# A selective-scan kernel: the order of dt and its product with u, and who multiplies by B

**Trace summary.** The page is one execution under the profiler, slowest core; times in us unless marked ns, Lnnn a source line. Parts: engine busy times, 40 slices in busy tenths (PEclk is TensorE's granted clock), DMA queues, the critical chain, the costliest instruction groups (busy, mean ns, idle before and its releaser), DMA issues. The chain is left out here.

```text
span 1893.8 us, 26675 instructions
## 1 busy us (share of the span) xinstructions
PE 1448.6 (76%) x7872; PEld 992.5 (52%) x7873; DVE 1197.2 (63%) x1279; ACT 943.8 (50%) x1835; POOL 1193.9 (63%) x740
## 2 busy tenths in 40 slices
PE   7677767777754799999946777767767671999993
PEld 4333333333323699999834334334333241999991
DVE  2688888888867222222243888888888946444443
ACT  5777787787842111111135777887887730111112
POOL 0689999999970344444201999999999921445530
PEclk9888888888877799999968878888888875999995
DMA  2776776776638011101043776776676662111114
GB/s 100 167 161 143 156 164 142 157 163 151 152 103 352 28 37 38 37 33 39 26 131 78 165 163 143 159 165 139 161 164 145 134 253 71 44 44 50 48 38 158
DMA packets 76249, 227.32 MB, mean 120 GB/s; under 512 B 11952, under 2 KB 27696, under 8 KB 66736
## 3 DMA queue, kind: packets, MB, share of 16 engines
q1 hardware_dynamic: 67952, 204.27, 43.5%
q0 software_dynamic: 8256, 22.56, 3.6%
HBM read 187.78 MB, written 38.99 MB: 120 GB/s over the span
## 5 line engine op out<-in xcount | busy, mean ns | idle before, releaser
L628 DVE TENSOR_TENSOR_SCAN L_h<-ps,L_h 128x770 f32<-128x770 f32 x384 | 654.2, 1746 | 53.1 <-ACT ps L517 52.8
L695 POOL TENSOR_TENSOR L_h<-L_h,L_cbq 128x1536 f32<-128x1536 f32 x192 | 607.5, 3176 | 52.7 <-DVE L_h L628 52.6
L517 ACT ACTIVATE ps<-L_dwq,L_negA 128x384 f32<-128x384 f32 x768 | 413.4, 574 | 123.4 <-DVE L_h L628 110.5
L381 PE MATMUL ps<-L_h,same 128*32 128x384 f32 x1536 | 217.1, 590 | 222.9 <-POOL L_h L695 222.9
L704 POOL TENSOR_TENSOR L_h<-L_dwq,L_cbq 128x1536 f32<-128x1536 f32 x96 | 331.4, 3452 | 32.7 <-DMA L_cbq<-cb_rows 32.7
L615 DVE TENSOR_TENSOR L_h<-L_dwq,ps 128x1536 f32<-128x1536 f32 x96 | 167.2, 1742 | 50.0 <-DMA L_dwq<-dw_rows 44.0
L381 PEld LDWEIGHTS ps<-L_h,same 128*32 128x32 f32 x1536 | 40.3, 116 | 300.0 <-POOL L_h L695 264.1
L1157 ACT ACTIVATE L0e_hT<-ps 128x512 f32<-128x512 f32 x86 | 51.4, 597 | 266.9 <-PE ps L1124 266.9
L1174 DVE COPY Xn<-L_w 128x2048 f32 x86 | 107.4, 1250 | 116.5 <-PE ps L1124 108.6
L1124 PE MATMUL ps<-L0e_xT,Xn 128*128 128x128 f32 x1376 | 159.3, 277 | 2.8 <-DVE Xn L1174 2.8
L1124 PEld LDWEIGHTS ps<-L0e_xT,Xn 128*128 128x128 f32 x1376 | 159.0, 194 | 4.3 <-issue 3.2
(11 more groups left out here) (282 smaller groups left out, 2171.0 us busy)
## 6 DMA issues: line engine op xcount, KB each, us to landing
L_dwq<-dw_rows SPq DMA_DIRECT2D x192, 384.0 KB, 6.5
L_cbq<-cb_rows SPq DMA_DIRECT2D x192, 288.0 KB, 10.6
dw_rows<-L_dw SPq DMA_DIRECT2D x48, 384.0 KB, 2.3
L_w<-in_up SPq DMA_DIRECT2D x16, 1024.0 KB, 11.8
L_w<-in_down SPq DMA_DIRECT2D x8, 1024.0 KB, 26.6
tok_rows<-Xn SPq DMA_DIRECT2D x6, 768.0 KB, 11.8
L0s_got<-results SPq DMA_DIRECT2D x18, 256.0 KB, 2.9
L1s_got<-results SPq DMA_DIRECT2D x18, 256.0 KB, 3.5
```

Of the source, the lines that this page charges most:

```text
L381: mm = nc.tensor.matmul(y_ps[g * QW:(g + 1) * QW, :], same[:, 0:QW], hc[:, (k % 2) * Q + g, :], start=False, stop=(k == Q - 1))
L517: nc.scalar.activation(da(c), dwq[:, r, c % Q, 0, :], ACT.Exp, scale=negA[:, 0, c:c + 1]).then_inc(sem["da"], 1)
L628: nc.vector.tensor_tensor_scan(h_pair(r, j), da_pair(j), h_pair(r, j), 0.0, ALU.mult, ALU.add).then_inc(sem["scan"], 1)
L695: nc.gpsimd.tensor_tensor(hc[:, at:at + Q, :], driven(r, k), spread(cbq[:, r, k, :]), ALU.mult).then_inc(sem["hc"], 1)
```

**Starting point.**

| what | value |
|---|---|
| time, median of 3 runs | 1899.12 us (1897.02 to 1899.79) |
| the profiled execution's own time / its span | 1895.75 us / 1893.8 us |
| TensorE matmul, busy | 1448.6 us (76%) |
| VectorE, busy | 1197.2 us (63%) |
| ScalarE, busy | 943.8 us (50%) |
| GpSimd, busy | 1193.9 us (63%) |
| stretch 350 to 450 us (Mamba, layer 0): GpSimd, VectorE, ScalarE, TensorE busy | 95.6, 87.5, 79.8, 75.0 of 100 us |
| granted TensorE clock in that stretch | 0.84 of full speed |

**Reference program.**

```python
u = silu(causal_conv4(x @ in_proj_u) + conv_b)
dt, B, C = split(u @ x_proj.T, [4, 16, 16])
dt = softplus(dt @ dt_proj.T + dt_b)
def step(h, (dt_t, B_t, C_t, u_t)):
    h = exp(dt_t * A) * h + (dt_t * u_t) * B_t     # 128 x 16 states
    return h, sum_n(h * C_t)
y = (scan(step) + u * D) * silu(z)
out = y @ out_proj.T
```

**Modification.** Four things. On TensorE `add_relu` and `add_log` of tile t+2 come ahead of `sum_y(t, r, 1)` instead of behind it. On VectorE `times_u` of the next tile comes ahead of scan 0 instead of behind it. TensorE spreads B a third time, for group 2, in each tile, ahead of `skip`. VectorE multiplies the first row of group 2 by it, between scans 2 and 3, and GpSimd's product of group 2 has three rows instead of four, so that VectorE makes nine of the 16 rows of products with B, and GpSimd seven. The counts of the semaphores follow.

```diff
             def spread_b(t, r, k):
-                wait(pe, sem["dbu"], 2 * t + k)
+                wait(pe, sem["dbu"], 3 * t + k)
...
                 if more == 2:
                     u_in(t + 2, img2, (2, 3, 4))
+                spread_b(t, r, 2)
                 skip(t, r)
...
                 sum_y(t, r, 0)
                 if more:
                     spread_b(t + 1, 1 - r, 0)
-                sum_y(t, r, 1)
                 if more == 2:
                     add_relu(t + 2)
                     add_log(t + 2)
+                sum_y(t, r, 1)
...
             def times_b(t, r, p, k):
-                dve.wait_ge(sem["b"], 2 * t + k + 1)
+                dve.wait_ge(sem["b"], 3 * t + k + 1)
...
                 wait(dve, sem["hc"], Q * (t - 2) + k + 1)
+                if k == 2:
+                    wait(dve, sem["carry"], 2 * t - 3)
+                    nc.vector.tensor_tensor(h[:, r, Q * k, 1:T + 1], dwq[:, r, 0, 1, :], b_ps, ALU.mult
+                                            ).then_inc(sem["dbu"], 1)
+                    return
...
             def scan(t, r, j):
...
-                if k < 2:
-                    dve.wait_ge(sem["dbu"], 2 * t + k + 1)
-                else:
+                if k < 3:
+                    dve.wait_ge(sem["dbu"], 3 * t + k + 1)
+                if k >= 2:
                     dve.wait_ge(sem["dbu_p"], 2 * t + k - 1)
...
             def tile(t, r, p, last):
+                if not last:
+                    times_u(t + 1, 1 - r, [(s_dw_row[r], 16 * (p + 1))])
                 for j in range(J):
                     scan(t, r, j)
-                    if j == 0 and not last:
-                        times_u(t + 1, 1 - r, [(s_dw_row[r], 16 * (p + 1))])
                     if j == 1:
                         times_b(t, r, p, 1)
...
+                    if j == 2:
+                        times_b(t, r, p, 2)
...
             def times_b(t, r, p, k):
...
-                nc.gpsimd.tensor_tensor(driven(r, k), dwq[:, r, :, 1, :], spread(cbq[:, r, Q + 3 - k, :]), ALU.mult
+                g = 1 if k == 2 else 0
+                nc.gpsimd.tensor_tensor(driven(r, k)[:, g:Q], dwq[:, r, g:Q, 1, :],
+                                        cbq[:, r, Q + 3 - k, :].unsqueeze(1).to_broadcast([P, Q - g, T]), ALU.mult
                                         ).then_inc(sem["dbu_p"], 1)
```

More of the change, by code:

```diff
@@ L747, in send @@
                 bc_out, dt_out, w = count(t + 1), count(t + 1), count(t + 1)
-                decayed, by_b, mixed, by_b_p = count((t - 1) * N), count((t - 1) * 2), count((t - 1) * Q), count((t - 1) * 2)
+                decayed, by_b, mixed, by_b_p = count((t - 1) * N), count((t - 1) * 3), count((t - 1) * Q), count((t - 1) * 2)
                 sp_.wait_ge(sem["bc_out"], bc_out)
```

**Forecast.** It took a ring through ScalarE's log, TensorE's dt sum, ScalarE's take, VectorE's dt*u and scan 1, and ScalarE again as the bound. Net loss 0.4 to 1.4 us a tile, taken as 0.7, times 46: 32 on 1899, 1931 us, range 1872 to 1962.

**Effect.** New time over old: 1.0302, so slower.

The changed kernel takes 1955.07 us (median of 4 runs, 1952.33 to 1957.26) against 1898.07 us of the kernel before: ratio 1.0302, 95% interval 1.0281 to 1.0323, 57 us more.

A forecast was written before the change was run, and what follows sets the result against it.

The forecast's parts named there:

- the sign: Whole kernel: forecast slower, at a chance of 0.63, against 0.27 for faster and 0.10 for within 0.2%.
- the largest term: VectorE, behind ScalarE's take of dt: dt*u and scan 0 now precede scan 1, a loss of 1.45 us a tile.
- The dt sum at low clock: TensorE, log to take: 4.3 us at clock 0.50 instead of 4.58 us, mostly low clock expected, 0.3 to 1 us gained.
- dt*u ahead of scan 0: VectorE: scan 1 begins about 3.05 us after the take began instead of 1.60 us, a loss of 1.45 us a tile.
- close the ring through scan 1: VectorE to ScalarE: from scan 1, ScalarE's silu, decays and softplus lead to the next log; tiles about 20.5 us apart.
- The y sum behind the dt sum: TensorE, log to take: the y sum leaves this stretch of 4.58 us, part of the 0.3 to 1 us gained.
- The third spread, "may add 0.3 us": TensorE: the extra spread of B pushes the skip matmul back and may add 0.3 us a tile.
- The clock, as the way to a faster kernel: TensorE: early relu part breaks the gap, clock stays at 1.00, 1865 us; no own chance, faster in all 0.27.
- that rival: TensorE's clock stays at 1.00: each tile gains 1.9 + 0.3 - 1.45 = about 0.75 us, giving 1865 us; no own chance.

**Why the prediction was right on the sign, and on which step it was wrong.**

The change made the kernel 3.0% slower (1898 to 1955 us) because it lengthened what TensorE does in order between two steps of ScalarE: from the end of the log of dt (the last step of the softplus) to the skip matmul (the term u*D), for which silu of u waits. This stretch, "the list", holds the sum of dt, sums of h*C into y ("y sums"), projections and spreads of B. From silu of u ScalarE takes 9.3 us to the next log, in every version, and in the changed kernel TensorE starts on the dt sum 0.05 us behind the log and has no gap up to the skip matmul: a ring, and its length is the distance of two tiles. The change put a y sum and a third spread of B onto the list and lengthened the part of it that runs at low clock. The list grew from 11.36 to 12.67 us in the mean, 1.31 us times 46 tiles being 60 us; "log to take", its head from the end of the log to ScalarE's take of the summed dt, got shorter all the same.

- **The time.** 1931 us was forecast, in a range of 1872 to 1962, with slower as the likeliest; 1955 came. The sign and the range held, but 33 us more were forecast and 57 measured, and the sign came by luck: the largest term, 1.45 us, is nothing, and without it the forecast's other terms (0.3 us lost, 0.3 to 1 us gained) give a kernel as fast as before or up to 32 us faster. Its terms make 0.45 to 1.45 us a tile, of which 0.7, near the low end, was taken.
- **The dt sum at low clock: right.** The forecast had the y sum gone from ahead of the dt sum, TensorE idle about 3.5 us ahead of the log, the clock low when the log part starts, and 4.3 us from log to take, 0.3 to 1 us less than before. TensorE idled 3.4 us, the clock was 0.50, and log to take was 4.14 us in the mean against 4.79, 0.65 us less.
- **dt*u ahead of scan 0, 1.45 us a tile: wrong.** The forecast had ScalarE's silu, decays and next log follow from VectorE's scan 1, which dt*u and scan 0 would now delay behind the take; this was the term that made it slower. With dt*u put back behind scan 0 the changed kernel still took 1952 us, and moved alone in the kernel before it gave 1892 against 1895 us. The step that failed was to close the ring through scan 1: ScalarE's silu of u starts when the skip matmul has ended, for which it already waited a little in the kernel before (0.16 to 0.28 us in the timeline; 1.32 us in the changed one). What VectorE did between the take and that point fitted beside TensorE's list.
- **The y sum behind the dt sum: counted as a gain, and it was a loss.** Before, it came ahead of the log part (the first matmuls of the dt sum that need the log), in part while TensorE would have waited for the log anyway. Moved behind, it is 0.78 us of the list at full clock and 1.44 us at half. Moving the dt sum alone took a microsecond off log to take (4.79 to 3.83) and still lengthened the list (11.36 to 11.53) and the kernel (ratio 1.007).
- **The third spread, "may add 0.3 us": too small.** On the list it is 0.64 us at full clock, shown by making it twice (tile 19.82 to 20.46 us). In the changed kernel at its own clock, the list with the spread and VectorE's ninth product is 0.91 us longer than without them, and the time goes from a ratio of 1.0095 to 1.0302 of the kernel before, about 39 us. It is the larger part of the outcome. The other 0.27 us goes with more low clock on the list: 3.8 us of each list without them, 4.6 us with them, in the mean. Alone in the kernel before they cost nothing (ratio 0.998). The likely reason, argued and not shown, is that GpSimd's relief paid for the spread there: in the kernel before the log part started 1.71 us behind the log in the mean, behind a y sum that had waited for GpSimd; and with 9 unread matmuls ahead of that y sum in both, the version with the spread and the relief took 1857 us, the one without them 1877 us. With the dt sum first it starts 0.05 us behind the log, so the relief buys nothing and the price of the spread is left.
- **The clock, as the way to a faster kernel: right as a mechanism, but not reached by the change.** The forecast named a clock that stays high as the strongest way to a faster kernel, 1865 us. The relu part of the dt sum, which needs no log, did come early and break TensorE's gap, but 3.4 us of idling stay ahead of the log, and the clock falls in it in every tile. With 16 unread matmuls in that gap the clock stayed at 1.00, log to take became 2.33 us, the list 10.48 us, and the changed kernel took 1850 us, 105 us less than without them and 2.3% less than the kernel before. The tile gained 0.82 us, where that rival had 0.75; that they agree is luck, as 0.75 has the 1.45 us of dt*u taken off.

The terms add up as follows. At full clock the list with the third spread but with the y sum ahead of the log took 9.57 us in the fast tiles of that version; less the 0.64 us of the spread, the order before would take about 8.9 us, an estimate. Before, it took 11.36 us, so about 2.4 us went to the low clock and to y sums that GpSimd let go late. By the granted clock 3.5 us of each list ran at 0.50 in the mean, which lost half of that, some 1.75 us; the late y sums are then some 0.7 us, both estimates. After, full clock gives 10.48 us, measured, and the low clock adds 2.19 us (4.6 us of each list at 0.50). So the list got about 1.55 us more work (0.78 the y sum, 0.64 the spread, the rest not assigned) and about 0.4 us more low clock, and lost the 0.7 us of GpSimd's lateness: 1.3 us.

The Trainium skill, TensorE: Matmul & The Clock Gate, "The HAM clock gate", says that the default state is the throttled one and that activity of the array releases it. This case's traces agree: in a tile of the changed kernel the clock fell from 1.00 to 0.50 in a gap of 3.4 us and was back at 1.00 about six microseconds after TensorE went on. For the warm-up at a kernel's start the same section puts the penalty at under 1% of a typical kernel span. Here the gap returns in nearly every one of 48 tiles, and filling it was worth 105 us of 1955, 5.4%.

**What to carry to other kernels.**

Before costing a move on one engine's list, find the wait that closes the ring in the next tile, and count everything in order between its two ends on each engine. A matmul taken from ahead of the critical wait and put behind it is added to the ring, and so can be the microseconds of low clock that it used to take up while nothing was due. When TensorE idles briefly in every tile and its granted clock falls there, try work that nothing reads in the gap before any reordering. Here that took 16 short matmuls a tile and gave 105 us, where neither reordering alone gained anything (ratios 1.007 and 0.999).

**What the runs showed of the hardware that was not expected.**

- With the low clock, tiles can alternate. With the third spread and ninth product alone they were 18.9 and 22.0 us in turn, and with dt*u moved alone 19.4 and 21.4 to 23.6 us, log to take being 2.37 us in the fast tile and 4.4 to 6.6 us in the slow one. The two even out to 20.4 and 20.7 us, so parts that look harmless alone (ratios 0.998 and 0.999) say little about their sum. With the clock kept at 1.00 by 18 unread matmuls a tile, the third spread's version had tiles of 19.2 to 20.0 us.
- A higher mean granted clock does not mean a shorter time: 0.84 of full speed in the kernel before and 0.89 in the changed one, which is 3% slower. What counts is the low stretch on the ring: on the list alone the mean fell from 0.84 to 0.82.
- TensorE went from 75% to 90% busy in the stretch from 350 to 450 us between the kernel before and the filled one, without slowing GpSimd or VectorE: their products of 1536 columns with C and their scans kept 3.2 us and 1.75 us.
